# In two of the four edge walks, TensorE picks every thirteenth row by one-hot products instead of GpSimd gathering it

## What was changed

In walk2 and walk3 GpSimd gathers only steps 0 to 11 of each half. For step 12, VectorE first puts the 128 source indices on a diagonal, and TensorE multiplies that by ones, which spreads them over all partitions. VectorE compares them with the node numbers and so makes a one-hot matrix of 25 x 128 columns. TensorE then picks the rows by 25 accumulated float32 products of one-hot tiles with `layer.rows`, and VectorE merges the result straight from the bank. The one-hot buffers, index banks and result banks are double. On TensorE the tiles of the own product are now interleaved with the picks, one after each of the first five picks of three turns.

```diff
--- before.py
+++ after.py
@@ -446,7 +446,64 @@
         pass
-def edge_walk(c, name, table, reduce, work=None):
+class RowPicks:
+    def __init__(self, c, sb, name, rows):
+        self.c, self.rows = c, rows
+        self.halves = 2 * TURNS
+        self.node = sb("node", [P, NT])
+        self.node_i = sb("node_i", [P, NT], I32)
+        self.src = sb("pick_src", [P, self.halves])
+        self.diag = sb("pick_diag", [P, 2, P])
+        self.hot = sb("pick_hot", [P, 2, NT, P])
+        self.numbered, self.ready, self.diag_ready, self.spread, self.hot_ready, self.picked = c.sems(
+            name, "numbered", "pick_ready", "diag_ready", "src_spread", "hot_ready", "picked")
+    def number(self, pool):
+        pool.iota(self.node_i[:, :], pattern=[[P, NT]], base=0, channel_multiplier=1).then_inc(self.numbered, 1)
+    def prepare(self, vec):
+        vec.wait_ge(self.numbered, 1)
+        vec.tensor_copy(self.node[:, :], self.node_i[:, :]).then_inc(self.ready, 1)
+        vec.tensor_copy(self.src[:, :], self.c.src[:, 0:LANE].rearrange("p (m j) -> p m j", j=RING)[:, :, RING - 1]
+                        ).then_inc(self.ready, 1)
+        vec.wait_ge(self.ready, 2)
+    def spread_bank(self, h):
+        return self.c.bank[6 + h][:, 0:P]
+    def picked_bank(self, h):
+        return self.c.bank[h][:, 0:D]
+    def diagonal(self, vec, m, h):
+        vec.tensor_scalar(self.diag[:, h, :], self.c.ident[:, :], self.src[:, bass.ds(m, 1)], None, ALU.mult
+                          ).then_inc(self.diag_ready, 1)
+    def compare(self, vec, m, h):
+        vec.wait_ge(self.spread, m + 1)
+        vec.tensor_tensor(self.hot[:, h, :, :], self.spread_bank(h).unsqueeze(1).to_broadcast([P, NT, P]),
+                          self.node[:, :].unsqueeze(2).to_broadcast([P, NT, P]), ALU.is_equal
+                          ).then_inc(self.hot_ready, 1)
+    def spread_src(self, pe, m, h):
+        pe.wait_ge(self.diag_ready, m + 1)
+        pe.matmul(self.spread_bank(h), self.c.ones[:, :], self.diag[:, h, :], start=True, stop=True
+                  ).then_inc(self.spread, 1)
+    def pick(self, pe, m, h, walked, steps):
+        pe.wait_ge(self.hot_ready, m + 1)
+        pe.wait_ge(walked, steps)
+        for t in range(NT):
+            last = pe.matmul(self.picked_bank(h), self.hot[:, h, t, :], self.rows[:, t, :], start=(t == 0),
+                             stop=(t == NT - 1))
+        last.then_inc(self.picked, 1)
+def edge_walk(c, name, table, reduce, work=None, rows=None):
@@ -479,6 +536,8 @@
             name, "flipped", "summed", "back", "carry_rows", "run_in", "merged", "fixed")
         for w in work:
             w.buffers(sb)
+        picks = RowPicks(c, sb, name, rows) if rows is not None else None
+        gathered = RING - 1 if picks else RING
         block = own.enter_context(nc.Block())
         def slots(engine, which, group, between):
@@ -502,10 +561,12 @@
         @block.gpsimd
         def _(pool):
+            if picks:
+                picks.number(pool)
             with pool.Fori(0, TURNS) as i:
                 for h in range(2):
                     pool.wait_ge(idx_ready, i * 2 + h + 1)
-                    for j in range(RING):
+                    for j in range(gathered):
                         if j % 2 == 0:
                             pool.wait_ge(walked, i * TURN + (h * RING + min(j + 2, RING) + 1))
@@ -529,17 +590,26 @@
                 vec.tensor_copy(mark[:, h, :], restart[:, bass.ds(at, RING)])
                 vec.tensor_copy(idx[:, h, :], c.src[:, bass.ds(at, RING)]).then_inc(idx_ready, 1)
-            def walk_turn(i, piece):
+            def walk_turn(i, piece, ahead=True):
                 for h in range(2):
                     for j in range(RING):
                         for q, (first, _) in enumerate(PARTS):
                             if j == first:
                                 vec.wait_ge(stored[q], i * 32 + (h + 1) * 16)
-                        vec.wait_ge(arrived[j], i * 32 + (h + 1) * 16)
+                        if j < gathered:
+                            vec.wait_ge(arrived[j], i * 32 + (h + 1) * 16)
+                            row = ring[:, j, :]
+                        else:
+                            vec.wait_ge(picks.picked, i * 2 + (h + 1))
+                            row = picks.picked_bank(h)
                         vec.wait_ge(walked, i * TURN + (h * RING + j + CREDIT))
                         vec.scalar_tensor_tensor(out=state[:, j, :], in0=state[:, (j - 1) % RING, :],
-                                                 scalar=mark[:, h, j:j + 1], in1=ring[:, j, :],
+                                                 scalar=mark[:, h, j:j + 1], in1=row,
                                                  op0=join, op1=merge).then_inc(walked, 1)
+                        if picks and j == 2 and (ahead or h == 0):
+                            picks.compare(vec, i * 2 + (h + 1), 1 - h)
+                        if picks and j == 8 and ahead:
+                            picks.diagonal(vec, i * 2 + (h + 2), h)
                         piece(h * RING + j)
                     vec.wait_ge(walked, i * TURN + ((h + 1) * RING + CREDIT))
                     stage(i + 1, h)
@@ -556,7 +626,14 @@
                 for r in range(w.TURNS):
                     walk_turn(i + r, lambda n: w.piece(vec, g, r * TURN + n))
-            slots(vec, "vector", group, lambda i, w: walk_turn(i, lambda n: w.between(vec, n)))
+            if picks:
+                picks.prepare(vec)
+                picks.diagonal(vec, 0, 0)
+                picks.diagonal(vec, 1, 1)
+                picks.compare(vec, 0, 0)
+            slots(vec, "vector", group,
+                  lambda i, w: walk_turn(i, lambda n: w.between(vec, n), ahead=w is not work[-1] or len(work) > 1))
             vec.memset(scanned[:, :, 0:1], nothing)
             vec.wait_ge(flipped, 1)
@@ -587,7 +664,31 @@
         @block.tensor
         def _(pe):
-            slots(pe, "tensor", lambda i, g, w: w.turn(pe, "tensor", g), lambda i, w: None)
+            def pick_half(i, h, ahead):
+                picks.pick(pe, i * 2 + h, h, walked, i * TURN + (h * RING + CREDIT - RING))
+                if ahead:
+                    picks.spread_src(pe, i * 2 + (h + 2), h)
+            def group(i, g, w):
+                if not picks:
+                    w.turn(pe, "tensor", g)
+                    return
+                for r in range(w.TURNS):
+                    for h in range(2):
+                        pick_half(i + r, h, True)
+                        if 2 * r + h < J:
+                            w.tile(pe, g, 2 * r + h)
+            def between(i, w):
+                if picks:
+                    for h in range(2):
+                        pick_half(i, h, False)
+            if picks:
+                for h in range(2):
+                    picks.spread_src(pe, h, h)
+            slots(pe, "tensor", group, between)
             pe.wait_ge(walked, LANE + CREDIT)
             for k in range(KD):
                 last = pe.transpose(c.bank[0][:, k * P:k * P + P], state[:, RING - 1, k * P:k * P + P],
@@ -2183,18 +2284,21 @@
             eng.sem_inc(self.cols_ready, J)
             eng.sem_inc(self.ready, J)
+    def tile(self, eng, g, j):
+        c = self.c
+        eng.wait_ge(self.staged, g * J + (j + 1))
+        eng.wait_ge(self.cols_ready, g * J + (j + 1 + J - reuse(j, 2)))
+        to_columns(eng, c.bank[2 + j % 2], self.rows[:, j % 2, :], c.ident[:, :]).then_inc(self.flipped, 1)
+        eng.wait_ge(self.cols_ready, g * J + (j + 1 + J))
+        eng.wait_ge(self.ready, g * J + (j + 1 + J - reuse(j, 2)))
+        own_product(eng, c, c.bank[4 + j % 2][:, 0:D], [self.cols[:, j % 2, k, :] for k in range(KD)],
+                    self.w, self.b).then_inc(self.product, 1)
     def turn(self, eng, which, g):
         c = self.c
         if which == "tensor":
             for j in range(J):
-                eng.wait_ge(self.staged, g * J + (j + 1))
-                eng.wait_ge(self.cols_ready, g * J + (j + 1 + J - reuse(j, 2)))
-                to_columns(eng, c.bank[2 + j % 2], self.rows[:, j % 2, :], c.ident[:, :]
-                           ).then_inc(self.flipped, 1)
-                eng.wait_ge(self.cols_ready, g * J + (j + 1 + J))
-                eng.wait_ge(self.ready, g * J + (j + 1 + J - reuse(j, 2)))
-                own_product(eng, c, c.bank[4 + j % 2][:, 0:D], [self.cols[:, j % 2, k, :] for k in range(KD)],
-                            self.w, self.b).then_inc(self.product, 1)
+                self.tile(eng, g, j)
         if which == "scalar":
             for j in range(J):
@@ -2614,11 +2718,13 @@
                 kv = KeyValue1(c)
                 edge_walk(c, "walk1", d["h"], "max0", (kv, Mixed1(c, kv, layer)))
                 update(c, "update1", layer, d["w_m1_t"], out_rows=d["a1"])
-                edge_walk(c, "walk2", d["a1"], "max0", (Own(c, "own2", layer, d["w_m2_t"], d["L1_gnn_bm2"]),))
```

(5 more changed lines are left out.)

## The computation

```python
def _pool_max(h, edge_src, edge_dst):
    pooled = jax.ops.segment_max(h[edge_src], edge_dst, num_segments=N)
    cnt = jax.ops.segment_sum(jnp.ones((edge_dst.shape[0],), h.dtype), edge_dst, num_segments=N)
    return jnp.where((cnt > 0)[:, None], pooled, jnp.zeros((), h.dtype))
...
h1 = jax.nn.relu(embeddings @ Wp1.T + bp1)
p1 = _pool_max(h1, edge_src, edge_dst)
x = jax.nn.relu(jnp.concatenate([embeddings, p1], axis=1) @ Wm1.T + bm1)
p2 = _pool_max(x, edge_src, edge_dst)            # the second walk of this layer (walk2)
y2 = jax.nn.relu(jnp.concatenate([x, p2], axis=1) @ Wm2.T + bm2)
x = _layernorm(y2 + x, ln2_g, ln2_b)
p3 = _pool_max(x, edge_src, edge_dst)            # the third (walk3)
y3 = jax.nn.relu(jnp.concatenate([x, p3], axis=1) @ Wm3.T + bm3)
```

## The kernel as it stood

| | |
|---|---|
| measured, median of 3 runs | 3282.64 us (3277.93 to 3283.06) |
| the profiled execution | 3289.76 us, span 3288.0 us |
| mean granted TensorE clock | 0.652 |
| busy: PE, PEld | 1538.7 us (47%), 1063.7 us (32%) |
| busy: DVE, ACT | 1470.0 us (45%), 480.0 us (15%) |
| busy: POOL | 2002.3 us (61%) |
| HBM | 180 GB/s over the span |
| gathers of walk2 and walk3 (832) | start from 1765.4 to 2895.4 us, update2 lying between |

### One profiled run, no edit

How to read it: one execution, slowest core, us unless ns; L and a number is a source line. 1 busy time by engine, 2 the same in 40 slices (tenths; PEclk the granted TensorE clock), 3 DMA queues, 4 the chain that set the end, 5 groups by cost and what they waited for, 6 DMA issues and landing times. The chain is left out here.

```text
span 3288.0 us, 32839 instructions
## 1 busy us (share of the span) xinstructions
PE 1538.7 (47%) x6392; PEld 1063.7 (32%) x6392; DVE 1470.0 (45%) x3709; ACT 480.0 (15%) x1291; POOL 2002.3 (61%) x2108
## 2 busy tenths in 40 slices
PE   3358765657993754366657700000573000035770
PEld 2125543447992422133334300000331000034660
DVE  5456675352224435555543444443644444457223
ACT  2002211112232311110103200000320000023220
POOL 2777777405552057777766777776477777750661
PEclk9668877758996566665556555555755555565895
DMA  6666666306436156666655666665366666630446
GB/s 228 230 223 217 208 213 207 112 24 189 141 114 215 64 187 225 216 218 214 213 179 175 207 207 208 208 207 196 107 208 210 208 207 209 209 121 33 136 126 209
DMA packets 241359, 594.26 MB, mean 181 GB/s; under 512 B 55158, under 2 KB 129684, under 8 KB 241300
## 3 DMA queue, kind: packets, MB, share of 16 engines
q0 software_dynamic: 97856, 265.95, 27.9%
q1 hardware_dynamic: 143444, 327.68, 26.8%
HBM read 329.31 MB, written 264.15 MB: 180 GB/s over the span
## 5 line engine op out<-in xcount | busy, mean ns | idle before, releaser
L540 DVE SCALAR_TENSOR_TENSOR walk_state<-walk_state,walk_mark,walk_ring 128x256 f32<-128x256 f32 x1664 | 805.6, 484 | 972.3 <-DMA walk_ring<-a,walk_idx 602.3
L513 POOL DMA_INDIRECT walk_ring<-a,walk_idx x832 | 795.9, 957 | 292.4 <-issue 179.8
L513 POOL DMA_INDIRECT walk_ring<-h,walk_idx x416 | 405.1, 974 | 185.9 <-issue 93.0
L513 POOL DMA_INDIRECT walk_ring<-z,walk_idx x416 | 408.1, 981 | 177.2 <-issue 93.9
L593 PE MATMUL bank<-ident,walk_state 128*128 128x128 f32 x8 | 2.8, 448 | 792.9 <-DVE walk_state L540 792.9
L593 PEld LDWEIGHTS bank<-ident,walk_state 128*128 128x128 f32 x8 | 1.2, 204 | 795.4 <-DVE walk_state L540 794.7
L1632 PE MATMUL bank<-experts_cols,experts_up_w 128*128 128x128 f32 x1496 | 195.5, 282 | 17.0 <-DMA experts_up_w<-in_L_ffn_w 8.5
L1632 PEld LDWEIGHTS bank<-experts_cols,experts_up_w 128*128 128x128 f32 x1496 | 184.2, 199 | 19.6 <-issue 16.4
L1649 PE MATMUL bank<-experts_down_w,experts_hidden 128*128 128x256 f32 x736 | 182.3, 385 | 0.2 <-issue 0.2
L1690 DVE TENSOR_TENSOR experts_result<-bank,experts_down_b 128x256 f32<-128x256 f32 x120 | 50.9, 424 | 288.3 <-PE bank L1649 288.3
L1574 POOL DMA_INDIRECT expert_out<-experts_result,experts_idx x120 | 118.4, 987 | 91.5 <-DVE experts_result L1690 66.1
(11 more groups left out here) (392 smaller groups left out, 2711.8 us busy)
## 6 DMA issues: line engine op xcount, KB each, us to landing
state<-walk_state SPq DMA_DIRECT2D x128, 896.0 KB
state<-walk_state SPq DMA_DIRECT2D x128, 768.0 KB
walk_ring<-a,walk_idx POOLq DMA_INDIRECT x832, 4.1
walk_mix_cols<-z_cols SPq DMA_DIRECT2D x20, 640.0 KB, 6.4
finish_y_in<-expert_out SPq DMA_DIRECT2D x20, 640.0 KB
experts_up_w<-in_L_ffn_w SPq DMA_DIRECT2D x22, 512.0 KB, 6.0
experts_down_w<-in_L_ffn_w SPq DMA_DIRECT2D x22, 512.0 KB, 5.5
walk_ring<-z,walk_idx POOLq DMA_INDIRECT x416, 4.5
```

The costliest lines, as they stand in the source:

```text
L513: pool.indirect_dma_start(ring[:, j, :], None, table[:, :], bass.IndirectOffsetOnAxis(idx[:, h, j:j + 1], 0)).then_inc(arrived[j], 16)
L540: vec.scalar_tensor_tensor(out=state[:, j, :], in0=state[:, (j - 1) % RING, :], scalar=mark[:, h, j:j + 1], in1=ring[:, j, :], op0=join, o ...
```

## Measured

The edit saved 1.7% of the run time.

The changed kernel takes 3226.82 us (median, 3223.2 to 3229.54) against 3282.85 us for the kernel before, timed beside it: a ratio of 0.983, 95% interval 0.981 to 0.985, or 56 us less. The profiled execution took 3227.21 us, with a span of 3225.4 us against 3288.0 us, and its mean granted clock rose from 0.652 to 0.789.

The account below looks back on a forecast made before the run. The prediction took GpSimd's gather issue, one every 1.25 us, to bound the second and third walks. Its sum was 3283 - 80 (64 gathers fewer) + 12 (slow clock start) = 3215 us, range 3196 to 3300.

Parts of the forecast that it names:

- GpSimd's issue sets the pace, not the bytes and not VectorE: Second and third walks: GpSimd issues one row gather every 1.25 us and sets the pace; VectorE, 40% busy, is not the limit.
- 64 x 1.25 = 80 us come off: Second and third walks: one gather of thirteen goes, 2 x 32 in all; a half falls from 16.2 to 15.0 us.
- VectorE takes the comparison: Each half: VectorE gains a comparison of 3200 elements, 3.6 us, works about 10.5 of 15.0 us; the ring absorbs the pause.
- TensorE fits, because its dense stream gets the high clock: Each half: 25 more products on TensorE, about 14 us with the rest at full clock, just inside 15.0 us.
- what could have turned the result: Picked walks: TensorE's clock stays mixed, a half takes 18 us, 115 us are added, about 3400 us; chance of slower 0.23.
- The share of a half: TensorE in each half: pick 11.3 us at full clock, with index spread and own product (2.5 us) about 14 us.
- A slow start that costs some 12 us over both walks: Second and third walks: TensorE reaches the high clock only after a slow start, adding some 12 us in all.

## Afterwards

### Why the prediction was right, and where its sum was off

The prediction was 3215 us, faster by 68 us; measured were 3226.8 us, faster by 56 us. The main cause of the gain is the one it named: in these walks time is the number of gathers that GpSimd issues, at 1.25 us each, and the change takes away 64 of 832.

- **GpSimd's issue sets the pace, not the bytes and not VectorE.** Right. With half the bytes in every gather of the two walks, the kernel before took 3283.1 against 3282.7 us. With the picks made but the thirteenth row gathered too, 3292.0 us: the gain was gone. With 11 gathers a half instead of 12, both without picks, the time fell by another 83.5 us, where 64 x 1.25 = 80 were due (79.8 us in the walks, 3.4 us at their ends, where the drain fell too). The Trainium skill, "DMA: Bandwidth & Descriptors", section "SWDGE vs HWDGE vs iDMA", says that for DMAs issued from GpSimd a processor of that engine computes the descriptors in software. The half rows agree: as many rows, half the bytes, 80 or 81 gathers in 100 us either way.

- **64 x 1.25 = 80 us come off.** The term was right for the count, but the walks gave 70.3 us from first to last gather. The rest, about 10 us, went into longer gathers: between the two traces the mean of one rose from 957 to 971 ns, and summed over all of them the time above 946 ns rose from 9.2 to 19.4 us. It needs no picks: with 12 gathers and no picks at all this sum was 19.3 us and the halves 15.3 us, the same. But more work beside the gathers can also do it: with the picks beside 13 gathers the sum was 17.8 us, and with every comparison made twice 27.6 us. With half rows it fell to 5.6 us. What makes a gather long is open.

- **VectorE takes the comparison.** Right: estimated 3.6 us, measured 3.48 us, and VectorE was 65 to 69% busy. Even with the comparison made twice the kernel was only 7.5 us slower.

- **TensorE fits, because its dense stream gets the high clock.** Right, and this was what could have turned the result. A pick took 11.06 us at the full clock (11.3 estimated). The clock was 0.93 to 0.97 in stretches of 100 us of the two walks, where TensorE was 88 to 92% busy. The share of a half was put at 14 us; with six products more a pick TensorE was 98% busy at a clock of 1.00 and a half took 15.65 us, which leaves an estimated 13.0 us for the 25 products and the rest. The Trainium skill, "TensorE: Matmul & The Clock Gate", Part 1, has the gate give the full rate to a busy array and half the rate to an idle one. The second walk agrees at both ends: 0.50 with TensorE idle, 0.93 to 0.97 at 89 to 92% busy, and 1.00 at 98%; but in the kernel before, TensorE at 74% busy with gaps between its tiles had stayed at 0.50, so a busy share alone does not tell the clock. Pushed against its limit, TensorE therefore lost less than its busy share at 0.93 suggested: six more products cost 26 us, not the 100 us I expected.

- **A slow start that costs some 12 us over both walks.** This is the term that was wrong. The first picks of the two walks took 12.54 and 13.44 us instead of 11.06, and no merge waited for them; with 12 gathers a half and no picks at all the kernel took the same 3227.0 us. In its place stand two losses that the prediction did not have: the 10 us of longer gathers, and the end of the walks. There GpSimd's drain, the instruction that closes its part of a stage, took 6.59 us where it had taken 1.20 us. From the start of the last gather to the next stage's first fetch the two walks took 18.9 + 18.6 us before and 22.9 + 22.4 us after, 7.8 us more. The sum is then 80 - 10 - 8 = 62 us, against 62.6 us between the spans of the two profiled executions; outside the walks the changed kernel's trace was 3 us longer ahead of them and 4 us shorter behind them, which nearly cancels. The medians are only 56 us apart, since the profiled execution of the kernel before, 3289.8 us, lay 7 us above its median. That the forecast came within 12 us is in part luck: a wrong term of 12 us stood where the two missing losses, 18 us, belonged.

- **What the drain depends on.** Not on the iota, the instruction with which GpSimd makes the table of node numbers at the start of a walk: added alone to the kernel before, it left the drains at 1.20 us and the time at 3281.6 us. It follows the number of DMAs that GpSimd issued in the walk, by 0.082 us each between 386 and 398, with 1.20 us at 418, both in the kernel before and with the picks beside 13 gathers. Why it is short there is open. One added drain right behind the gathers, in a wait for the last stores, brought the changed kernel to 3209.6 us, a ratio of 0.977 (0.976 to 0.979) to the kernel before, the fastest version that does all the work. In the kernel before, the same line did nothing (3285.7 us beside 3284.3 us).

### What to carry to other kernels

Where one engine's issue sets the pace, count its instructions: halving their bytes bought nothing, while one of thirteen replaced by work on an idle TensorE bought 70 of the 80 us of its share in the walks and 56 us in the whole. The picks themselves cost nothing that shows beside 12 gathers a half, and 9 us beside 13. Before counting an engine's spare room from its busy share, look at the clock it had: TensorE was 92% busy and still had an estimated 15% of the half to give. Look also at the end of the stage, since what an engine owes may only be paid in its drain; a drain placed in an existing wait gave back about 12 of the 17 us by which the best version beats the changed one.

### What the runs showed of the hardware

- GpSimd's drain at the end of a stage of gathers is not constant. By its DMAs in that stage it took 3.73 us (354), 6.59 (386), 7.08 (392), 7.57 (398) and 1.20 us (418): it rises with the count and falls back somewhere between 398 and 418. The work itself seems to go on rising: a drain placed right behind the last gather ended 6.4 us after it with 384 gathers and 9.3 us after it with 416. The drain was the same to 0.01 us wherever the count was the same, with picks or without.
- An indirect gather of 128 rows kept its interval of 1.25 us whether the rows had 512 or 1024 bytes.
- A gather now and then takes longer than its usual 0.95 us: before, 48 of 832 took more than 1.02 us and the longest 1.21 us; after, 94 of 768 and 1.36 us; with 12 gathers and no picks, 104 of 768 and 1.20 us.
- A comparison of 3200 float32 elements a partition, read from a bank, took 3.48 us, 1.09 ns an element.
